# Half-angle cosine, tanh in a session of its own, a respaced mask scan and staged constant loads in a three-layer attention kernel

**Profile.** The page is one execution under the profiler, slowest core; times in us unless marked ns, Lnnn a source line. Parts: engine busy times, 40 slices in busy tenths (PEclk is TensorE's granted clock), DMA queues, the critical chain, the costliest instruction groups (busy, mean ns, idle before and its releaser), DMA issues.

```text
span 1541.3 us, 21378 instructions
## 1 busy us (share of the span) xinstructions
PE 1210.4 (79%) x7586; PEld 505.4 (33%) x7586; DVE 881.2 (57%) x2330; ACT 902.3 (59%) x1011; POOL 446.3 (29%) x531
## 2 busy tenths in 40 slices
PE   5486789788987888778896888779897788868652
PEld 2233233324342343324332243324333243313122
DVE  2546455566565656557566665556565666455444
ACT  2553566675656756576656756666556757454730
POOL 3535113312252223503243222602243122101203
PEclk9688799999998999899998999989998999988976
DMA  3103465564756554574746645674646547777620
GB/s 119 42 1 69 121 157 150 131 181 112 163 130 170 146 127 113 137 205 103 171 110 156 169 107 145 136 182 126 148 120 130 171 104 188 176 194 159 201 87 16
DMA packets 104686, 206.86 MB, mean 134 GB/s; under 512 B 10368, under 2 KB 66048, under 8 KB 104576
## 3 DMA queue, kind: packets, MB, share of 16 engines
q1 hardware_dynamic: 103424, 201.24, 52.6%
q0 software_dynamic: 1152, 4.19, 0.9%
HBM read 184.43 MB, written 20.97 MB: 133 GB/s over the span
## 4 chain that ended last, share of the span: by engine, by line
PE 50%; DMA 15%; DVE 15%; ACT 10%; issue 7%; POOL 3%; SPq 1%; ACTq 0%; DVEq 0%; POOLq 0%
PE psM L1420 14%; DMA mask_t<-mask_dram 12%; PE psO L1568 10%; PE psM L1485 7%; PE psM L1431 6%; PE psS L1551 5%; PE psO L1533 4%; PE psS L1518 4%; ACT ex L733 3%; ACT ex L725 3%; DMA scratch<-stag 2%; DVE mask_t L888 2%; ACT L701 2%; DVE st L895 1%; DVE stag L1004 1%
## 5 line engine op out<-in xcount | busy, mean ns | idle before, releaser
L733 ACT ACTIVATE ex<-psS 128x1024 f32<-128x1024 f32 x512 | 507.4, 1024 | 332.3 <-PE psS L1551 331.2
L1568 PE MATMUL psO<-ex,vals 128*17 128x512 f32 x2048 | 292.8, 646 | 20.7 <-DVE oT L1016 16.5
L610 POOL TENSOR_SCALAR_AFFINE_SELECT ex<-ex 128x256 f32<-128x256 f32 (+1 forms) x224 | 108.7, 500 | 592.1 <-ACT ex L725 591.6
L888 DVE SCALAR_TENSOR_TENSOR mask_t<-mask_t 128x512 f32<-128x512 f32 x256 | 185.4, 726 | 161.0 <-DMA mask_t<-mask_dram 160.7
L1551 PE MATMUL psS<-q_st,k_st 64*128 64x512 f16 x1024 | 200.4, 405 | 65.3 <-ACT ex L733 62.2
L725 ACT ACTIVATE ex<-psS 128x1024 f32<-128x1024 f32 x160 | 162.8, 1022 | 6.8 <-PE psS L1518 6.6
L1551 PEld LDWEIGHTS psS<-q_st,k_st 64*128 64x128 f16 x1024 | 46.1, 94 | 333.7 <-ACT ex L733 169.3
L1431 PE MATMUL psM<-ident,stag 128*128 128x128 f16 x1024 | 82.9, 236 | 88.7 <-DVE stag L989 45.7
L1004 DVE CAST stag<-psM 128x512 f16<-128x512 f32 x64 | 44.2, 690 | 136.4 <-PE psM L1485 136.3
L804 ACT ACTIVATE k_st<-psM 128x1024 f16<-128x1024 f16 x64 | 65.7, 1026 | 94.8 <-PE psM L1431 94.1
L1518 PE MATMUL psS<-q_st,k_st 128*128 128x384 f16 (+3 forms) x512 | 100.8, 312 | 24.3 <-ACT ex L725 16.1
(11 more groups left out here) (135 smaller groups left out, 1753.6 us busy)
## 6 DMA issues: line engine op xcount, KB each, us to landing
mask_t<-mask_dram SPq DMA_DIRECT2D x256, 512.0 KB, 4.9
scratch<-stag SPq DMA_DIRECT2D x64, 256.0 KB, 2.2
k_st<-scratch SPq DMA_DIRECT2D x128, 128.0 KB, 6.0
q_st<-scratch SPq DMA_DIRECT2D x128, 128.0 KB, 4.3
xT<-xT_dram SPq DMA_DIRECT2D x8, 512.0 KB, 7.6
x_tok<-x_dram SPq DMA_DIRECT2D x8, 512.0 KB, 8.8
ctxT<-ctxT_dram SPq DMA_DIRECT2D x8, 512.0 KB, 5.7
out_dram<-y POOLq DMA_DIRECT2D x8, 512.0 KB, 7.5
```

Of the source, the lines that this page charges most:

```text
L610: nc.gpsimd.affine_select(out=view, in_=view, compare_op=ALU.is_ge, fill=0.0, base=0, pattern=[[0, view.shape[1]], [1, P]], channel_multip ...
L733: nc.scalar.activation(ex2(g), pair(b, 2, g)[:, :], ACT.Exp, scale=DH ** -0.5).then_inc(sem["exps2"], 1)
L888: v.scalar_tensor_tensor(low, low, 0.0, high, ALU.not_equal, ALU.logical_or, accum_out=mask_bad[:, n:n + 1]).then_inc(sem["mask_seen"], 1)
L1568: ins = mm(psO[0][32 * stream:32 * stream + VW, :], vals2[:, kb, 2 * q + hh, :], ex2(2 * i + hh)[:, j * BANK:(j + 1) * BANK], start=(kb == ...
```

**Timings so far.**

| | before |
|---|---|
| median of 3 runs | 1538.34 us (1528.35 to 1545.24) |
| profiled execution, its own time | 1542.9 us |
| span in the profile | 1541.3 us |
| mean granted TensorE clock | 0.914 |
| TensorE matmuls busy | 1210.4 us (79%) |
| ScalarE busy | 902.3 us (59%) |
| VectorE busy | 881.2 us (57%) |
| GpSimd busy | 446.3 us (29%) |
| DMA | 206.86 MB, mean 134 GB/s |

**Task.**

```python
# B=8, S=512, D=256, H=16, DH=16
# layer 1, "phase" attention
q_amp = softplus(x @ Wq_amp.T);  k_amp = softplus(x @ Wk_amp.T)      # per head
q_phi = pi * tanh(x @ Wq_phi.T); k_phi = pi * tanh(x @ Wk_phi.T)
q_amp = q_amp / sqrt(mean(q_amp**2, -1) + 1e-6)                      # k_amp as well
scores = (q_amp*cos(q_phi) @ (k_amp*cos(k_phi)).T
          + q_amp*sin(q_phi) @ (k_amp*sin(k_phi)).T) / sqrt(16) * exp(score_log_scale)
x = layernorm(x + softmax(causal(scores)) @ (x @ Wv.T) @ Wo.T)
# layer 2, differential cross attention with ctx, heads of 2 x 16, mask (8,16,512,512)
s1, s2 = q1 @ k1.T / 4 + mask, q2 @ k2.T / 4 + mask
out = (softmax(s1) - lam * softmax(s2)) @ v
lam = exp(sum(lq1*lk1)) - exp(sum(lq2*lk2)) + 0.8
x = layernorm(x + (rmsnorm(out) * rms_scale * 0.2) @ W_o)
# layer 3: router keeps the top 384 of 512 tokens
x = layernorm(x + where(selected, gelu(x @ w_block), x))
```

**Change tried.** There are four parts. (1) The cosine is computed from the half angle: cos(pi t) = 1 - 2 sin(pi t / 2)^2, so both sines of ScalarE read tanh itself and VectorE squares and scales afterwards; before, VectorE took |t| and ScalarE sin(pi/2 - pi|t|). (2) The tanh moves to slot 39 under a table that has exp too; the sines stay between two table loads, at slot 41. (3) The mask is scanned at the slots of a list instead of every second slot, and in a slot the scan stands behind the copies out of psM and the splits; some other VectorE jobs swap places, and the first half of the second key projection moves from slots 34 and 37 to 41 and 42. (4) The constants are loaded in another order with three semaphores, each engine waits for what it needs, and the lambda work, the scaling of w_o2 and the reordering of w_q2 and w_k2 go into the first turn.

```diff
-TABLES = dict(exp_ln=6, gelu_tanh=11, sin_tanh=18)
+TABLES = dict(exp_ln=6, exp_tanh=0, gelu_tanh=11, sin_tanh=18)
-K2_EARLY, Q2_EARLY, V2_EARLY = {34: 0, 37: 1}, {45: 0, 51: 1}, 38
+K2_EARLY, Q2_EARLY, V2_EARLY = {41: 0, 42: 1}, {45: 0, 51: 1}, 38
-RS_AT, TRIG_AT, ROTATE_AT = 40, 40, 41
+RS_AT, TANH_AT, TRIG_AT, ROTATE_AT = 39, 39, 41, 41
+SCANS = (0, 2, 4, 5, 7, 8, 10, 12, 13, 16, 17, 19, 21, 23, 25, 26, 28, 29, 31, 33, 35, 36, 38, 39, 43, 45, 48, 52, 54, 57, 60, 62)
...
# SyncE
+            load(head_scale[:], t["log_scale"].partition_broadcast(P), amp_in)
+            load(w_amp[:, :, 0:D], chunks("WqaT"), amp_in)
             load_xT(Batch(0))
+            load(w_amp[:, :, D:], chunks("WkaT"), amp_in)
+            load(w_phi[:, :, 0:D], chunks("WqpT"), phi_in)
+            load(w_phi[:, :, D:], chunks("WkpT"), phi_in)
+            load(w_v1[:], chunks("WvT"), phi_in)
+            load(lam_in[:], t["lam4"].partition_broadcast(P), late_in)
...
-                    if n % 2 == 0:
-                        m = n // 2 + 2
+                    if n in SCANS:
+                        m = SCANS.index(n) + 2
...
# ScalarE
-            def phases(b):
-
-                table("sin_tanh")
-                halves = [slice(0, 2), slice(2, TB)]
+            def phase_tanh(b):
+                table("exp_tanh")
                 for i, h in enumerate(halves):
                     wait(act, b, "phi_sb", 2 * i + 1)
                     nc.scalar.activation(sn[:, h, :], sn[:, h, :], ACT.Tanh).then_inc(sem["tanh"], 1)
+
+            def phases(b):
+
+                table("sin_tanh")
                 for i, h in enumerate(halves):
                     wait(act, b, "tanh", i)
                     wait(act, b, "ss1", 2 * i + 1)
                     nc.scalar.activation(tt[:, h, :], sn[:, h, :], ACT.Sin, scale=PI_IN).then_inc(sem["sin"], 1)
                 for i, h in enumerate(halves):
-                    wait(act, b, "abs_t", i)
-                    nc.scalar.activation(sn[:, h, :], sn[:, h, :], ACT.Sin, scale=-float(np.pi), bias=float(np.pi / 2)
-                                         ).then_inc(sem["cos"], 1)
+                    wait(act, b, "sin", i)
+                    nc.scalar.activation(sn[:, h, :], sn[:, h, :], ACT.Sin, scale=PI_IN / 2).then_inc(sem["half_sin"], 1)
                 table("exp_ln")
...
# VectorE
-            def phase_magnitudes(b):
+            def cosines(b):
+
                 for i, h in enumerate((slice(0, 2), slice(2, TB))):
-                    wait(dve, b, "sin", i)
-                    v.scalar_tensor_tensor(sn[:, h, :], sn[:, h, :], -1.0, sn[:, h, :], ALU.mult, ALU.max
-                                           ).then_inc(sem["abs_t"], 1)
+                    wait(dve, b, "half_sin", i)
+                    v.tensor_tensor(sn[:, h, :], sn[:, h, :], sn[:, h, :], ALU.mult).then_inc(sem["half_sq"], 1)
+                    wait(dve, b, "half_sq", i)
+                    v.tensor_scalar(sn[:, h, :], sn[:, h, :], -2.0, 1.0, ALU.mult, ALU.add).then_inc(sem["cos"], 1)
...
-                    if X is not None and n % 2 == 0:
-                        scan_mask(X, n // 2)
...
+                    if A is not None and n in SPLIT1_LATE:
+                        split_self(A, 1, SPLIT1_LATE[n])
+                    if P_ is not None and n in SPLIT1_EARLY:
+                        split_self(P_, 0, SPLIT1_EARLY[n])
+                    if X is not None and n in SCANS:
+                        scan_mask(X, SCANS.index(n))
+                    if T is not None and n == LAST_BACK:
+                        cross_reciprocals(T)
...
-                    if P_ is not None and n == TRIG_AT + 2:
-                        phase_magnitudes(P_)
+                    if P_ is not None and n == TRIG_AT + 1:
+                        cosines(P_)
...
# TensorE
-            pe.wait_ge(const_in, 16 * N_CONST)
+            pe.wait_ge(amp_in, 16 * N_AMP)
             pe.wait_ge(pool_const, POOL_CONST)
-            pe.wait_ge(dve_const, DVE_CONST)
+            pe.wait_ge(dve_const, DVE_FIRST)
```

More of the change, by code:

```diff
@@ L63 @@
 SPLIT1_LATE, T1_LATE = each(7, 2), each(11, 2)
-K2_EARLY, Q2_EARLY, V2_EARLY = {34: 0, 37: 1}, {45: 0, 51: 1}, 38
+K2_EARLY, Q2_EARLY, V2_EARLY = {41: 0, 42: 1}, {45: 0, 51: 1}, 38
 AMP, PHI, V1 = each(26, 3), {27: 0, 30: 1, 33: 2, 36: 3}, (41, 42)
-RS_AT, TRIG_AT, ROTATE_AT = 40, 40, 41
+RS_AT, TANH_AT, TRIG_AT, ROTATE_AT = 39, 39, 41, 41
 SPLIT1_EARLY, T1_EARLY = each(47, 3), each(49, 3)
+SCANS = (0, 2, 4, 5, 7, 8, 10, 12, 13, 16, 17, 19, 21, 23, 25, 26, 28, 29, 31, 33, 35, 36, 38, 39, 43, 45, 48, 52, 54, 57, 60, 62)
+assert len(SCANS) == 2 * H
 LAST_BACK, MEAN_AT, RMS_AT, ATT2_AT, WO2_AT = 3, 7, 8, 10, (12, 13)
@@ L149 @@
     abs_x=TB, exp_x=TB, ln_x=TB, relu=TB, softplus=TB, v1_sb=2, sq1=TB, ss1=TB, rs_ln=1, rs=1, rs_scaled=1, amp_n=TB,
-    phi_sb=TB, tanh=2, sin=2, abs_t=2, cos=2, w_cos=TB, w_sin=TB, hi1=4 * TB, lo1=4 * TB, dup1=6 * TB,
+    phi_sb=TB, tanh=2, sin=2, half_sin=2, half_sq=2, cos=2, w_cos=TB, w_sin=TB, hi1=4 * TB, lo1=4 * TB, dup1=6 * TB,
     q1_stacked=2 * TB, k1_stacked=2 * TB, den1=QUADS1, rden1=QUADS1, att1=QUADS1,
@@ L282, in build @@
         w_in, w_ready = ctx.enter_context(nc.semaphore("w_in")), ctx.enter_context(nc.semaphore("w_ready"))
-        const_in, const_ok = (ctx.enter_context(nc.semaphore(n)) for n in ("const_in", "const_ok"))
+        amp_in, phi_in, late_in = (ctx.enter_context(nc.semaphore(n)) for n in ("amp_in", "phi_in", "late_in"))
         passed = ctx.enter_context(nc.semaphore("passed"))
@@ L430, in build @@
         block = ctx.enter_context(nc.Block())
-        N_CONST, POOL_CONST, DVE_CONST = 14, 7, 12
+        N_AMP, N_PHI, N_LATE = 3, 3, 8
+        POOL_CONST, DVE_FIRST, DVE_LAMBDA, DVE_LAST = 7, 6, 9, 11
         @block.sync
@@ L438, in chunks, with load @@
                 return t[name].rearrange("(c p) n -> p c n", p=P)
[L440 to L458, removed]
+            def load(dst, src, landed):
+                sp_.dma_start(dst, src).then_inc(landed, 16)
             def load_xT(b):
@@ L507, in stack2 @@
                                       scratch[r, part].rearrange("(h d) s -> d h s", h=HALF)).then_inc(st_in[r], 16)
+            load(head_scale[:], t["log_scale"].partition_broadcast(P), amp_in)
+            load(w_amp[:, :, 0:D], chunks("WqaT"), amp_in)
             load_xT(Batch(0))
+            load(w_amp[:, :, D:], chunks("WkaT"), amp_in)
[3 more added lines that the diff above has]
+            load(lam_in[:], t["lam4"].partition_broadcast(P), late_in)
+            load(w_o1[:], chunks("WoT"), late_in)
+            for i, name in enumerate(("xW_q", "xW_k")):
+                sp_.dma_start(w_new[i], chunks(name)).then_inc(w_in, 16)
+            load(w_v2[:], chunks("xW_v"), late_in)
+            load(w_o2[:], chunks("xW_o"), late_in)
+            load(w_ffn[:], chunks("w_block"), late_in)
+            load(w_route[:], t["w_router"].partition_broadcast(P), late_in)
+            load(rms_col[:], t["rms_tiled"], late_in)
+            load(half_mask[:], t["half_rows"], late_in)
             for turn in MAIN:
@@ L568, in _, with order_weights @@
             pool.wait_ge(pool_const, POOL_CONST)
[L570 to L577, removed]
+            def order_weights():
+                pool.wait_ge(w_in, 2 * 16)
+                for i, w in enumerate((w_q2, w_k2)):
+                    for c in range(DC):
+                        for half in range(2):
+                            cols = slice(half * D, (half + 1) * D)
+                            nc.gpsimd.tensor_copy(w[:, c, cols].rearrange("p (j h d) -> p j h d", j=2, h=HALF),
+                                                  w_new[i][:, c, cols].rearrange("p (h j d) -> p j h d", j=2, h=HALF)
+                                                  ).then_inc(w_ready, 1)
             def square_amplitudes(b, a):
@@ L664, in body @@
                             rotate(P_, a)
+                        if P_.n == 0:
+                            order_weights()
             def again(b):
@@ L703, in table, with lambda_exps @@
                     act_func_set_id=TABLES[functions]))
-            act.wait_ge(const_in, 16 * N_CONST)
+            table("exp_ln")
+            act.wait_ge(amp_in, 16 * N_AMP)
+            nc.scalar.activation(head_scale[:], head_scale[:], ACT.Exp).then_inc(act_const, 1)
             act.wait_ge(pool_const, POOL_CONST)
[L707 to L710, removed]
+            def lambda_exps():
+                act.wait_ge(dve_const, DVE_LAMBDA)
+                nc.scalar.activation(lam_sum[:], lam_sum[:], ACT.Exp).then_inc(act_const, 1)
             def rsqrt(b, out, in_, scale, eps, ready, ln_event, event):
@@ L757, in log_part @@
                 nc.scalar.activation(tt[:, a, :], tt[:, a, :], ACT.Ln, bias=1.0).then_inc(sem["ln_x"], 1)
-            def phases(b):
-                table("sin_tanh")
-                halves = [slice(0, 2), slice(2, TB)]
+            halves = [slice(0, 2), slice(2, TB)]
```

(47 more changed lines are left out.)

**Estimate beforehand.** TensorE, 79% busy, was taken to bound the kernel, with gaps where it waits for ScalarE or VectorE. Start, phases and mask gave 1538 - 9 - 16 - 15 = 1498 us; predicted 1500 us, 1468 to 1532 us.

**Outcome.** Run time went down by 4.1%.

The changed kernel takes 1471.51 us (median of 4 runs, 1470.3 to 1473.06) against 1533.34 us for the kernel before in the same comparison: a ratio of 0.9592, 95% interval 0.952 to 0.9664, or 62 us. The profiled execution took 1473.06 us, with a span of 1471.4 us and a mean granted TensorE clock of 0.933 (before: 0.914). The trace of the kernel before is of an execution of 1542.9 us, 10 us above its median, so the two traces differ by more (70 us) than the medians do.

A forecast was written before the change was run, and what follows sets the result against it.

The forecast's parts named there:

- start: Before the first matmul: it comes at about 8 us instead of 17.93 us, with four loads ahead; counted as 9 us.
- phases: ScalarE's tanh and sines: 1.6 us a batch saved, longest stop halved, TensorE less dry; 2 us a batch, 16 us.
- mask: VectorE's 160.7 us of waits for mask transfers: copies go ahead, scans thin out from slot 39 to 57; 15 us.
- a wait that nothing stands behind costs nothing: VectorE's mask waits: the reason given for counting only a tenth of 160.7 us, 15 us.
- Copies out of psM and splits go ahead of the scan: VectorE's order within a slot: counted with the thinned scans in the mask gain of 15 us.
- Everything follows from it: Kernel start: all later work moves forward with the first matmul, so the earlier start counts 9 us.
- VectorE gets two more passes a batch, behind which little waits: VectorE's work in the phases: two added passes a batch hold up little; no separate time was given.
- Tanh computed apart: ScalarE's phases: tanh apart takes 3.4 us, the sines' session 6.8 us; one load more, 1.28 us, but no wait.
- The way to a slower kernel: Scans outside slots 39 to 57 and moved key stacks delay transfers: about 1569 us; chance of over 1% slower 0.10.

**Why the change was faster, and where the prediction was right and wrong.**

The forecast was 1500 us, 1468 to 1532 us, from three terms: start 9 us, phases 16 us, mask 15 us. Measured: 1471.51 us, 3.5 us above the lower end of the range. Direction and range held; the gain was 62 us where 38 to 40 us were counted. That it still fell into the range was in part luck: the mask was counted at a third of its worth, the moved key projections at nothing, and the 25 us of start and phases are not in the result.

**The main cause is the list of slots at which the mask is scanned and loaded.** Put alone into the kernel before, it gave 1482.4 us against 1530.1 us, 48 us; with every second slot put back alone in the changed kernel, the time rose from 1471.5 to 1501.8 us. The list takes two of eight mask loads out of the last quarter of a batch's slots and two of four out of the eight slots ahead of it, and puts them into the first 40 slots, where the DMA engines are 54% busy in the mean and TensorE 88%. The last quarter, where the DMA engines are 86% busy and TensorE 75%, went from 28.6 to 23.3 us a batch, half of what a batch gained.

Why the last quarter got shorter is read from the traces and not shown. Its bytes fit (two loads are 4.6 us at its 227 GB/s). So does the wait: there SyncE stands at a store of queries before it issues the next mask load, and VectorE's waits for the mask fell from 160.7 us in the whole run to 83.7 us. No run changed the one without the other. And the bytes are not all: with eight loads back in the last quarter, but each scan behind its slot's copies, it took 25.3 us and not 28.6 us, and slots 16 to 31, a part of which is 90% busy with transfers, took two more loads and stayed about 49.9 us long.

- *Mask, counted as 15 us, a tenth of 160.7 us of waits, "a wait that nothing stands behind costs nothing".* This is the step that was mis-sized: the list brought 48 us alone. The mechanism that was named, late transfers that hold VectorE while TensorE needs a copy, is seen in the trace (VectorE at the scan until 855.14 us, the copy for TensorE behind it), but the tenth was a guess. The sum of waits is also no measure of the cost: with the list kept and the scan moved to the front of its slot VectorE waited 104.5 us for the mask instead of 83.7 us, and the kernel took 1453.4 us, 18 us less.
- *Copies out of psM and splits go ahead of the scan, counted among the gains.* With the list, that order cost 18 us; in part because the scan then stands ahead of the next slot's copies (TensorE waited 2.08 us for one such copy, and 1.46 us with the scan ahead in its slot), and the rest is open. With even slots it cost nothing (ratio 0.976 with the copies ahead, 0.9823 with the scan ahead, intervals that overlap).
- *Start, 9 us.* The first matmul came at 7.22 us instead of 17.93 us, 10.7 us earlier. But the first exp of cross attention came only 3.6 us earlier (165.6 against 169.2 us). "Everything follows from it" held only with the old phases: the changed kernel with these had that exp at 155.8 us, and the kernel before with list and moved keys at 165.6 us. The new phases and the scaling of rs moved ahead of the normalisation took the 10 us back while the pipeline fills, where nothing hides them; with that scaling alone moved back the exp came at 159.8 us.
- *Phases, 16 us.* With the old phases and the old place of that scaling the kernel took 1473.4 us, 2 us more (6 us by the ratios, intervals that overlap). In the middle of the run they bring some 3 us a batch, more than the 2 us counted, and the fill takes it back. "VectorE gets two more passes a batch, behind which little waits" was the step that failed: TensorE waits for the copy behind them, 3.4 us at a time and six times, where that wait occurred once in the whole run before (3.7 us).

```profile
PE psM L1455 <- DVE xT L1116: 20.4, 6, 3.4
```

- *Tanh computed apart, between table loads of its own.* It shortens the longest stretch without an exp, as said, and brings nothing measurable: with tanh back among the sines the kernel took 1464.8 us (ratios 0.9576 and 0.9592). The Trainium skill, "ScalarE: Activation LUTs", section "What ACT_TABLE_LOAD costs", puts a switch at 1283 ns and a drain of about 1380 ns more. The trace agrees with the first number and not with the second: the exp behind the load starts 1.29 us after the load does, and the load starts as the sine ends.

```profile
780.59 1.99 ACT L783 ACTIVATE work<-work 128x1024 f32<-128x1024 f32 x2
782.59 1.28 ACT L706 ACT_TABLE_LOAD   x1
783.88 1.94 ACT L740 ACTIVATE ex<-psS 128x1024 f32<-128x1024 f32 x2
```

- *The moved key projections were named only as a risk, crowding the transfers.* They are worth 11 us: 1482.4 to 1471.7 us on top of the list in the kernel before, and 1482.3 us when put back in the changed one. They give TensorE work while ScalarE makes sines.
- *The way to a slower kernel, later transfers, 1569 us.* It did not come: VectorE's waits for the mask fell. Its sum, 1538 - 9 + 40, also left out the extra table loads that it named, 8 x 1.28 = 10 us.

List and keys alone give 1471.7 us, as the whole change does. So the rest (start, phases, order within the slot) comes to nothing in sum, out of parts of either sign: 10 us from the start, 10 us lost again in the fill, 3 us a batch from the phases, 18 us lost by the order. How much of the gain is the clock wasn't isolated. TensorE's busy time fell by 15 us; that the shorter waits brought the higher clock, and not the other way round, is an inference.

**What to carry to other kernels.**

Look at the DMA share and at TensorE's idle time by stretch before spreading a stream of loads evenly over the program: here loads were taken out of a stretch in which the DMA engines were 86% and TensorE 75% busy, and put where TensorE was 88% busy anyway. Judge a wait by what stands behind it and not by its length, and try each part of a bundle alone: here the list and the two key slots gave as much as the whole change. Work that is hidden in the middle of a pipeline stands bare while it fills, so a change that lengthens it there must be counted at both places.

**What the hardware showed that was not expected.**

VectorE's normalisation of x, the same 128x256 operation on the same tile, took 405 to 412 ns before and 1145 ns in the median after. Its instructions before, after, and with the scaling of rs put behind it (ns min/median/max):

```profile
L905 DVE TENSOR_SCALAR x_tok<-x_tok,mv,rstd x32: 405/408/412, 135.0 to 1328.1; 128x256 f32<-128x256 f32 x32
```

```profile
L924 DVE TENSOR_SCALAR x_tok<-x_tok,mv,rstd x32: 402/1145/1291, 124.6 to 1258.9; 128x256 f32<-128x256 f32 x32
```

```profile
L924 DVE TENSOR_SCALAR x_tok<-x_tok,mv,rstd x32: 405/408/414, 124.7 to 1251.2; 128x256 f32<-128x256 f32 x32
```

In the change, GpSimd runs four multiplies of 1.1 us at the same time (4.36 us from 772.56 us, the normalisations 3.60 us from 772.40 us), since the scaling that releases them moved ahead of the normalisation; with that one line moved back, the 408 ns are back. The Trainium skill, "SBUF — State Buffer", section "SBUF: two separate sides", says that VectorE and GpSimd share one pair of ports as an exclusive lock, held for a whole instruction. The trace agrees: in the median each of VectorE's operations (1145 ns) lasts about as long as one of GpSimd's (1103 ns). The passes of the new cosine fit this too: in one batch the first took 0.69 us from 782.99 us, with GpSimd idle from 781.15 to 783.76 us, and the second 1.64 us from 784.85 us, beside two multiplies of GpSimd:

```profile
L959 DVE TENSOR_SCALAR work<-work x16: 693/1164/1640, 37.4 to 1119.1; 128x1024 f32<-128x1024 f32 x16
```
